# One order for all engines over eight attention groups, PSUM banks from a table, and a second norm by halves

## The diff under test

- The order of every engine and of the loads is written out, stage call by stage call, for all eight groups, in place of head, loop and drain. TensorE's former waits inside the stages become `after_...` calls between them.
- Each use of PSUM has its bank in a table (`K_BANK`, `Q_BANK`, `V_BANK`, `S_BANK`, `T_BANK`, `PV_BANK`, `O_BANK`), all eight banks being one pool.
- The largest V scale is found after the first K terms and the product for it comes after the first unit of group 2.
- `keep_clock_up`: 8 products at the start (6 before), 2 ahead of the first K unit, none in group 1 (4 and 4 before), 7 around the second norm (7 before); they read `out_t` and not `out_t_pool`.
- The residual is loaded transposed into `out_t_pool`, where GpSimd's sum begins, and not added by a product with the identity.
- Group 7's values, inverse sums and normalisation go by pairs; group 6 is normalised on GpSimd. Three buffers for scaled outputs instead of two; the share of heads between ScalarE and VectorE stays.
- The sum before the second norm is in two banks, with statistics on each half; the first gate and up products take the two halves one after the other. `down_32` is cast tile by tile as its loads land, and the last chunk's products finish one half of the output first.
- x's second tile is loaded from ScalarE's queue; the gate load comes after all O loads, the up load after it.
- The last O cast stays on VectorE.

```diff
-CLOCK_START, CLOCK_FIRST, CLOCK_NORM, CLOCK_HALVES = 6, 4, 6, 1
+CLOCK_START, CLOCK_FIRST, CLOCK_NORM, CLOCK_HALVES = 8, 2, 6, 1
+SCALED_RING = 3
+K_BANK = [[3, 0], [3, 0], [3, 7], [6, 7], [7, 1], [7, 0], [0, 4], [7, 1]]
+Q_BANK = [[4, 2, 5, 1], [2, 5, 1, 7], [3, 0, 3, 5], [4, 6, 2, 6], [4, 2, 7, 5], [3, 1, 4, 1], [5, 2, 5, 3], [4, 2, 7, 0]]
+V_BANK = [5, 0, 5, 6, 0, 6, 0, 4]
...
 # loads (SyncE's queue)
-                load_v(0)
-                load_k(2)
-                load_q(2, 0)
-                load_q(2, 1)
-                load_v(1)
-                sp.dma_start(mask[:], causal).then_inc(d_mask, 16)
-                load_v(2)
...
-                sp.dma_start(x_res, x_own).then_inc(d_own, 16)
-                sp.dma_start(up_16[:], wu).then_inc(d_up, 16)
-                load_o(LAST - 1)
-                load_o(LAST)
-                sp.wait_ge(q_cast, of_q_cast(GROUPS - 1, PAIRS - 1))
-                sp.dma_start(gate_16, wg).then_inc(d_gate, 16)
+                load_k(2)
+                load_table(mask[:], causal, d_mask)
+                load_q(1, 0)
+                load_k(3)
+                load_q(1, 1)
+                load_v(0)
+                load_q(2, 0)
+                load_k(4)
+                load_v(1)
...
+                load_table(out_t_pool[:].rearrange("p (c t) -> p c t", c=KT), x_own, d_own)
...
+                load_o(5)
+                load_v(7)
+                load_o(6)
+                load_o(7)
+                load_gate()
+                load_table(up_16[:], wu, d_up)
+                load_down(4, 7)
...
 # TensorE, start
-                k_unit(0, 0)
-                k_unit(0, 1)
-                pe.wait_ge(m_chain, 4)
-                pe.matmul(ps_pv[:, 0:P], ones[:], v_diag[:], start=True, stop=True).then_inc(m_mm, 1)
-                for h in range(HPG):
-                    q_unit(0, h)
-                k_unit(1, 0)
-                k_unit(1, 1)
-                pe.wait_ge(ln_32, TILES)
-                keep_clock_up(ps_s[1], CLOCK_FIRST)
-                q_unit(1, 0)
-                q_unit(1, 1)
-                v_unit(0)
-                q_unit(1, 2)
-                q_unit(1, 3)
-                keep_clock_up(ps_s[1], CLOCK_FIRST)
-                k_unit(2, 0)
-                k_unit(2, 1)
-                scores(0)
+                keep_clock_up(7, CLOCK_FIRST)
+                k_unit(0, 0)
+                q_unit(0, 0)
+                q_unit(0, 1)
+                k_unit(0, 1)
+                after_rows(0)
+                q_unit(0, 2)
+                after_k(0, 0)
+                k_unit(1, 0)
+                after_k(0, 1)
+                k_unit(1, 1)
+                q_unit(0, 3)
+                after_k(1, 0)
+                k_unit(2, 0)
+                largest()
+                after_largest()
+                k_unit(2, 1)
+                after_q(0, 1)
+                q_unit(1, 0)
...
+                q_unit(1, 3)
+                after_q(0, 0)
+                after_q(1, 0)
+                scores(0)
+                after_rows(1)
+                k_unit(3, 0)
...
 # TensorE, drain and norm
-                pe.matmul(sum_bank[:], ident[:], x_res, start=True, stop=False)
-                for h in range(HPG):
-                    output(LAST, h)
...
+                transposes(7, 0)
+                after_output(4, 1)
+                values(6)
+                after_output(5, 0)
+                output(5, 3)
+                after_transposes(7, 0)
+                values(7, 0)
+                after_output(5, 1)
+                transposes(7, 1)
+                after_transposes(6, 0)
+                output(6, 0)
...
+                sum_of(0)
+                sum_of(2)
+                sum_of(1)
+                after_output(7, 3)
+                keep_clock_up(4, CLOCK_NORM)
+                columns_2(0)
+                columns_2(1)
+                after_output(6, 1)
+                keep_clock_up(3, CLOCK_HALVES)
...
 # the second norm's statistics (VectorE)
-                statistics(TILES, [sum_bank[:]])
+                    for i in range(2):
+                        dve.wait_ge(f_x2, i + 1)
+                        dve.bn_stats(bn[:, TILES + i, :], sum_banks[i][:, 0:HALF]).then_inc(ln_bn, 1)
+                    dve.wait_ge(ln_bn, TILES + 2)
+                    dve.bn_aggr(mv[:, TILES, :], bn[:, TILES:TILES + 2, :].rearrange("p n s -> p (n s)")).then_inc(ln_mv, 1)
...
 # exponentials start on a block as soon as its maximum is there (ScalarE)
-                    act.wait_ge(s_least, of_block(g, j, 1))
                     for b in range(2):
+                        act.wait_ge(s_least, of_block(g, j, b))
...
 # the residual starts GpSimd's sum
-                pool.memset(out_t_pool[:], 0.0).then_inc(o_zero, 1)
                 pool.memset(out_t[:], 0.0).then_inc(o_zero, 1)
...
                     if n:
                         pool.wait_ge(o_sum, n)
+                    else:
+                        pool.wait_ge(d_own, 16)
```

More of the change, by code:

```diff
@@ L41 @@
 LAST = GROUPS - 1
[L43 to L48, removed]
+VECTOR_HEADS = [
[3 rows of a table added]
+SCALED = [
+    (0, 2), (1, 2), (2, 2), (3, 2), (4, 2), (5, 2), (6, 0), (6, 1),
+    (6, 2), (7, 1)]
+SUMMED = 9
 TINY = 1e-30
@@ L56 @@
 HALF = HID // 2
-DOWN_LOADS = [[slice(2 * c, 2 * c + 2) for c in part] for part in (range(4), range(4, 7))]
-DOWN_LOADED = sum(len(part) for part in DOWN_LOADS)
-DOWN_LAG = 1
+DOWN_LOADED = 7
 DOWN_EARLY = 4
@@ new lines, in _ @@
+                statistics_2()
+                normed_rest(0)
+                normed_rest(1)
+                hidden(0)
+                hidden_lo(0)
+                hidden(1)
+                hidden(2)
+                hidden_lo(1)
+                hidden(3)
+                hidden_lo(2)
+                hidden_lo(3)
+                hidden(4)
+                hidden(5)
+                hidden_lo(4)
+                hidden(6)
+                hidden_lo(5)
+                hidden_lo(6)
+                hidden(7)
@@ L972, in _ @@
[L972 to L982 removed]
+                rope_even_queries(4)
@@ L1273, in gate_up @@
                         for part, done in ((xn2_hi, ln_hi), (xn2_lo, ln_lo)):
-                            pe.wait_ge(done, TILES + 2)
-                            for w, bank, _ in weights:
-                                products(w, bank, 0, part)
+                            for i in range(2):
+                                pe.wait_ge(done, TILES + i + 1)
+                                for w, bank, _ in weights:
+                                    for k in (2 * i, 2 * i + 1):
+                                        pe.matmul(bank[:, 0:OWN], w[:, 0, k, :], part[:, k, :], start=k == 0 and part is xn2_hi,
+                                                  stop=k == KT - 1 and part is xn2_lo)
                     for w, bank, done in weights:
@@ L1283, in gate_up, with down_end @@
                         mm.then_inc(done, 1)
+                def down_end(c):
+                    for i, bank in enumerate(y_banks):
+                        for part, done in ((h_hi, f_hi), (h_lo, f_lo)):
+                            pe.wait_ge(done, c + 1)
+                            mm = pe.matmul(bank[:, 0:HALF], part[c % H_RING][:, 0:OWN], down_32[:, MT - 1, i * HALF:(i + 1) * HALF],
+                                           start=False, stop=part is h_lo)
+                        mm.then_inc(f_y_mm, 1)
                 def down(c):
@@ new lines, in _ @@
+                v_unit(0)
+                after_q(1, 2)
+                after_k(3, 0)
+                scores(1)
+                after_k(3, 1)
+                k_unit(4, 0)
+                after_q(2, 0)
+                q_unit(2, 2)
+                after_v(0)
+                q_unit(2, 3)
+                after_scores(1, 0)
+                k_unit(4, 1)
+                after_scores(0, 0)
+                q_unit(3, 0)
+                after_scores(1, 1)
+                q_unit(3, 1)
+                after_q(2, 1)
@@ new lines, in _ @@
+                after_v(2)
+                scores(2)
+                after_q(3, 2)
+                q_unit(4, 1)
+                after_v(1)
+                k_unit(5, 1)
+                after_k(5, 0)
+                q_unit(4, 2)
+                after_q(3, 3)
+                v_unit(3)
+                after_scores(2, 1)
+                q_unit(4, 3)
+                after_q(4, 0)
+                values(0)
+                after_scores(2, 0)
+                transposes(1, 0)
+                after_v(3)
@@ new lines, in _ @@
+                after_q(4, 1)
+                scores(3)
+                after_k(5, 1)
+                output(0, 0)
+                after_transposes(1, 0)
+                q_unit(5, 0)
+                after_q(4, 2)
+                transposes(1, 1)
+                after_transposes(0, 1)
+                q_unit(5, 1)
+                after_values(0)
+                q_unit(5, 2)
+                after_scores(3, 0)
```

(128 more changed lines are left out.)

1143 lines of the change are left out of this document (620 added, 523 removed), and 3 rows, old and new, of the table VECTOR_HEADS.

## What the kernel has to compute

```python
def attn(h):                                   # h: (4, 256, 512), layernormed
    q = h @ dequant(q_codes, q_scales)         # 32 heads of 128, codes - 8, a scale per 128 rows
    k = h @ dequant(k_codes, k_scales)         # 8 KV heads
    v = h @ dequant(v_codes, v_scales)
    q, k = rope(q), rope(k)
    p = softmax(q @ k.T / sqrt(128) + causal)  # 4 query heads share a KV head
    return (p @ v) @ dequant(o_codes, o_scales)

x = x + attn(layernorm(x))
n = layernorm(x)
x = x + (silu(n @ W_gate.T) * (n @ W_up.T)) @ W_down.T    # width 1792
```

## Where the time went without the edit

| | |
|---|---|
| median of 3 runs | 144.85 us (143.6 to 145.03) |
| the profiled execution's own time | 145.0 us |
| its span on the slowest core (core 1) | 143.0 us |
| spans of the eight cores | 139.0 to 143.0 us |
| mean granted clock of TensorE on core 1 | 0.964 |
| busy: TensorE, weight loads, VectorE, ScalarE, GpSimd | 125.3, 110.1, 102.1, 97.2, 84.5 us |
| chain that ended last, by engine | TensorE 42%, GpSimd 28%, issue 11%, VectorE 9%, DMA 4%, ScalarE 4% |
| read from memory | 30.18 MB, 213 GB/s over the span |

### Profiler output for the unedited kernel

The page is one execution under the profiler, slowest core; times in us unless marked ns, Lnnn a source line. Parts: engine busy times, 40 slices in busy tenths (PEclk is TensorE's granted clock), DMA queues, the critical chain, the costliest instruction groups (busy, mean ns, idle before and its releaser), DMA issues.

```text
span 143.0 us, 3724 instructions; the slowest of 8 cores (139.0 to 143.0 us)
## 1 busy us (share of the span) xinstructions
PE 125.3 (88%) x1306; PEld 110.1 (77%) x1306; DVE 102.1 (71%) x354; ACT 97.2 (68%) x244; POOL 84.5 (59%) x99
## 2 busy tenths in 40 slices
PE   5925997699987998999997999999679999999991
PEld 4623977479676887988986988988459896999991
DVE  0375797755895979999999999998592965342342
ACT  3059393266969899899998899694975896423240
POOL 3023059996785993995996995995763705900000
PEclk9995599999999999999999999999986999999999
DMA  4999999999999999999896499996981000000002
GB/s 113 204 240 300 320 305 338 285 302 346 311 338 318 278 363 269 317 283 273 275 287 215 160 230 317 281 343 220 275 333 52 5 0 0 5 2 5 0 0 73
DMA packets 8801, 30.67 MB, mean 215 GB/s; under 512 B 1104, under 2 KB 2000, under 8 KB 7504
## 3 DMA queue, kind: packets, MB, share of 16 engines
q1 hardware_dynamic: 8208, 30.15, 68.4%
q10 hardware_dynamic: 576, 0.30, 0.8%
HBM read 30.18 MB, written 0.26 MB: 213 GB/s over the span
## 4 chain that ended last, share of the span: by engine, by line
PE 42%; POOL 28%; issue 11%; DVE 9%; DMA 4%; ACT 4%; DVEq 0%; SPq 0%; POOLq 0%; ACTq 0%
PE ps_u L1265 9%; PE ps_u L1139 6%; POOL roped L886 5%; POOL turn L894 5%; POOL roped L898 4%; POOL prob L905 4%; DMA x_all<-x 4%; PE ps_s L1074 3%; POOL turn_k L875 3%; PE ps_u L1051 3%; PE ps_pv L1296 3%; PE ps_s L1296 2%; PE ps_u L1036 2%; PE ps_u L1152 2%; PE ps_u L1004 2%
## 5 line engine op out<-in xcount | busy, mean ns | idle before, releaser
L709 DVE SCALAR_TENSOR_TENSOR raw<-ps_u,unit_scale,raw 128x128 f32<-128x128 f32 x87 | 24.8, 342 | 2.7 <-ACT raw L413 2.0
L647 DVE SCALAR_TENSOR_TENSOR out_t<-ps_u,out_scale_m,out_t 128x128 f32<-128x128 f32 x84 | 22.9, 342 | 1.2 <-PE ps_u L1139 1.2
L1139 PE MATMUL ps_u<-heads_hi,wo 128*128 128x128 f16 x124 | 16.5, 223 | 1.4 <-ACT v_sb L376 1.2
L1036 PE MATMUL ps_u<-xn_hi,wq 128*128 128x128 f16 x116 | 16.2, 228 | 0.4 <-ACT wq L390 0.4
L1139 PE MATMUL ps_u<-heads_lo,wo 128*128 128x128 f16 x124 | 16.4, 222 | 0.0
L1036 PE MATMUL ps_u<-xn_lo,wq 128*128 128x128 f16 x116 | 16.1, 227 | 0.0
L905 POOL TENSOR_SCALAR prob<-prob,rinv 128x128 f32<-128x128 f32 (+1 forms) x24 | 9.7, 424 | 10.4 <-DVE rinv L730 8.4
L390 ACT ACTIVATE wq<-q_codes 128x1024 f16<-128x1024 int32 x15 | 15.5, 1059 | 0.0
L1139 PEld LDWEIGHTS ps_u<-heads_hi,wo 128*128 128x128 f16 x124 | 12.3, 100 | 3.0 <-issue 2.6
L428 ACT ACTIVATE prob<-prob,least 128x128 f32<-128x128 f32 (+1 forms) x32 | 14.2, 446 | 0.6
L1051 PE MATMUL ps_u<-wv,xn 128*128 128x128 f32 x112 | 14.0, 278 | 0.0
(11 more groups left out here) (147 smaller groups left out, 339.9 us busy)
## 6 DMA issues: line engine op xcount, KB each, us to landing
q_codes<-qc SPq DMA_DIRECT2D x16, 512.0 KB, 12.8
o_codes<-oc SPq DMA_DIRECT2D x8, 1024.0 KB, 8.8
v_codes<-vc SPq DMA_DIRECT2D x8, 512.0 KB, 13.4
k_codes<-kc SPq DMA_DIRECT2D x8, 256.0 KB, 11.5
down<-wd SPq DMA_DIRECT2D x7, 256.0 KB, 7.9
up<-wu SPq DMA_DIRECT2D x1, 1792.0 KB, 13.5
q_codes<-wg SPq DMA_DIRECT2D x1, 1792.0 KB, 12.7
x_all<-x SPq DMA_DIRECT2D x2, 256.0 KB, 4.6
```

The costliest lines, as they stand in the source:

```text
L647: dve.scalar_tensor_tensor(out=out_t[:, c, :], in0=out_bank(g, h)[:, kcols(c)], scalar=out_scale_m[:, c, HPG * g + h:HPG * g + h + 1], in1 ...
L709: dve.scalar_tensor_tensor(out=row, in0=halves_of(q_bank(g, h)[:, kcols(k)]), scalar=unit_scale[:, g, 1 + h, k:k + 1], in1=row, op0=ALU.mu ...
L1036: mm = pe.matmul(halves_of(q_bank(g, h)[:, kcols(k)]), wq[g % RING][:, h, k, :], halves_of(part[:, k, :])[:, :, 0:EARLY], start=part is xn ...
L1139: mm = pe.matmul(halves_of(out_bank(g, h)[:, kcols(c)]), wo[n][:, h, kcols(c)], part[n][:, h // 2, :, h % 2, :], start=part is heads_hi, s ...
```

## Expected

TensorE was taken to bound the kernel, with short spells in which another engine holds it. The terms 3.0 + 1.0 + 0.9 + 0.5 - 1.0 = 4.4 us gave 140.5 us, range 137.0 to 144.5.

## Timing with the edit

Change in run time: -5.7%.

| | before | after |
|---|---|---|
| median | 144.63 us | 136.49 us |
| ratio, 95% interval | | 0.943 (0.938 to 0.948) |
| the profiled execution's own time | 145.0 us | 137.01 us |
| its span on the slowest core | 143.0 us (core 1) | 135.2 us (core 0) |
| busy: TensorE, VectorE, ScalarE, GpSimd | 125.3, 102.1, 97.2, 84.5 us | 121.8, 101.8, 95.8, 86.7 us |

The kernel is 8.1 us faster, nearly twice what was forecast. All ratios leave out executions in which one die was held back by a lower clock, the medians beside them do not, and for the last two experiments few others were to be had, so they are told from single times and from the cores at the higher clock.

A forecast was written before the change was run, and what follows sets the result against it.

The forecast's parts named there:

- In the middle there is little to win.: Middle, read from 60 to 70 us: TensorE is busy 9.77 of 10 us, so no gain was counted there.
- VectorE at 9.75 of 10 us as a sign of no slack: Middle, 60 to 70 us: VectorE busy 9.75 of 10 us; no slack to absorb work done early, so start counted half.
- Start, 3.0 us from dropped fillers and filled idle time: Start: 2.37 us idle from 20 to 30 us plus two filler runs, 6.2 us together, counted half: 3.0 us gain.
- Drain, 1.0 us from work staggered by pair and filled with output products: Drain, 102 to 108 us: TensorE idles 1.78 us behind the last two groups' exponentials and normalisations; 1.0 us gain.
- Identity product, 0.9 us: End of attention: the product adding the residual, 0.91 us on the chain, goes as x_own starts GpSimd's sum; 0.9 us gain.
- Norm by halves, 0.5 us: Second norm, bridged by 2.59 us of fillers: statistics by halves and an earlier first gate product take 0.5 us off.
- Interleaving, 1.0 us against: All queues: they interleave more finely, so each wait that ends late holds all behind it; 1.0 us loss.
- The way to 147 us, gate and up weights too late: Feed-forward: weights queue behind last O load; cast slipping some 10 us, with middle stalls, gives 147 us; slower by over 1%: 0.11.

The follow-up runs named there:

- the last two experiments: Transposes later in the old-order kernel with fillers out, banks pooled, residual moved: 144.36 us; transposes two stages earlier in the kernel after: 141.46 and 141.96 us.

## Afterwards

### Why the prediction was wrong: the gain lay in the waits of the middle

The forecast was 140.5 us, 137.0 to 144.5; measured were 136.49 us (before 144.63), a ratio of 0.943 (0.938 to 0.948). The direction held; the size was half of what came.

Useful work below is TensorE's products, each counted with the spacing at which it is issued back to back (0.056 us for an f16 product of 128 columns); what TensorE takes beyond that is its loss.

**Main cause.** The new order of the engines, with the loads laid out for it, takes TensorE's waits out of the attention part. From 15 to 75 us of useful work TensorE lost 5.8 us before, 3.1 us of it ahead of transposes and 2.3 us ahead of output products, and 0.4 us in all after (medians of eight cores). In the old order TensorE came to a group's transposes 4.6 us of work after that group's scores (groups 2 to 5), while maxima, exponentials, inverse sums and normalisation were through 5.2 to 6.1 us after them; the transposes began 0.05 us after the normalisation, on every core. The new plan puts 7.8 to 13.2 us of other work between the two (groups 2 to 6), and the normalisation ends 0.14 to 5.04 us ahead of the transposes. GpSimd in the old loop shows the chain (start, duration, line, operation; in brackets idle time and what ended it):

```profile
start us, us, engine line op out<-in xcount [idle before <-releaser]
...
63.56 1.28 POOL L898 TENSOR_TENSOR roped<-roped,turn 128x512 f32<-128x512 f32 x1
66.48 1.62 POOL L905 TENSOR_SCALAR prob<-prob,rinv 128x128 f32<-128x128 f32 x4 [1.65 <-DVE rinv L730]
68.07 1.28 POOL L875 TENSOR_TENSOR turn_k<-raw_k,rope_tk 128x512 f32<-128x512 f32 x1
```

It has roped by 64.84 us and stands 1.65 us for the inverse sums; only then come the four normalisations that the transposes wait for. That the order brings it is shown by leaving the rest in place. With the fillers out, the banks pooled and the residual in GpSimd's sum, but the old order, the kernel took 144.24 us (0.998 of before). With the new loads alone it took 161.4 us, with the new order of the engines and the old loads 167.7 and 168.0 us, so the two are needed together. And from 50 to 75 us of work every kernel with the old order of the engines took 27.3 to 28.2 us and both with the new one 24.6 to 25.2 us, the one with the old loads too, on its cores at full clock.

Which single part of the order does it stays open. With the transposes (and ScalarE's copies of them) alone moved 0.9 us of work later in the old loop the normalisation was through 0.7 to 1.5 us ahead of them, and the kernel still took 144.36 us: TensorE now waited 2.5 us for ScalarE's O cast. So the distance of the transposes was the wait that one saw, and not the only one that held the loop. With the transposes of five groups moved 0.9 to 2.1 us of work earlier the new kernel took 141.46 and 141.96 us and lost 5 of its 8 us, part of it to banks that were still being read. The exponentials by block, the third buffer for scaled outputs and the last group's work by pairs were not tried apart from the order; ScalarE's idle time ahead of exponentials from 35 to 101 us was 0.6 us before (core 1), so the first can have given little.

**"In the middle there is little to win."** This step of the forecast failed, and it is the one that halved it. I read it from one stretch, 60 to 70 us, with TensorE busy for 9.77 of 10 us. Each f16 product there is shown with 0.22 us, but the next is issued 0.056 us later, so the shown time of the last product covers the first 0.17 us of every wait behind it. Counted by what TensorE issued, the work from 15 to 75 us, which ran from about 35 to 101 us before, took 65.8 us before and 60.4 us after: 5.4 us from a stretch for which I had counted none. Here the Trainium skill would have warned: its page "Perfetto Trace Analysis", section "Identifying the Most-Contended Engine", says that the busy share of matmuls is no good measure of how near TensorE is to its limit, and names the share of peak arithmetic and the busy share of weight loads instead. The trace bears that out in direction: weight loads were busy for 42.9 of the 50 us from 50 to 100 us before and 45.1 us after, while products show 47.9 and 49.3 us.

**VectorE at 9.75 of 10 us as a sign of no slack.** This was wrong too. With 32 of its accumulations cut to 2 columns (43.4 us busy for 47.4 us between 50 and 100 us) the old kernel ran at 0.998 of before (0.992 to 1.003). Here a busy share near one said that the engine's work fitted the time, not that the time came from it.

**Start, 3.0 us from dropped fillers and filled idle time.** This term failed too. By 15 us of useful work before and after are level, 23.9 and 23.8 us, so it came to 0.1 us: TensorE's loss there is 8.9 and 8.8 us. Taking both runs of fillers out of the old kernel gave nothing (1.002, 0.997 to 1.006): they stood where TensorE would have waited, and without them it was at the lower clock for 8.9 us of the attention part in place of 6.8 us. What the new start does is to feed the others. Before, on core 1:

```profile
core 1: us, PE busy (x) PEld busy (x) DVE busy (x) ACT busy (x) POOL busy (x), PEclk, DMA share, GB/s
12.00:50.00 38.00, 33.34 (x320) 28.67 (x320) 28.39 (x102) 25.78 (x64) 26.41 (x28) 0.93 0.99 313
50.00:100.00 50.00, 47.88 (x552) 42.90 (x552) 47.42 (x179) 44.24 (x112) 40.12 (x45) 1.00 0.89 273
```

and after, on core 0:

```profile
12.00:50.00 38.00, 32.75 (x323) 28.29 (x322) 32.89 (x110) 28.15 (x69) 29.56 (x31) 0.84 1.00 307
50.00:100.00 50.00, 49.25 (x560) 45.11 (x558) 47.35 (x181) 47.99 (x127) 44.00 (x51) 1.00 0.74 251
```

By 50 us VectorE has done 4.5 us more of its work (32.9 for 28.4), GpSimd 3.2 and ScalarE 2.4 us. The next 15 us of TensorE's work take 15.3 us in place of 17.5; these 2.2 us are part of the 5.4 us above, and that the early work of the others brings them is an inference which no run shows by itself.

**Drain, 1.0 us from work staggered by pair and filled with output products.** TensorE's waits there shrank as forecast, the size was low; that the staggering does it was not tried apart: the 5 us of work from 75 to 80 us took 6.7 us before and 5.0 us after, 1.7 us.

**Identity product, 0.9 us.** The product that added the residual is gone from TensorE, but with it, the fillers and the old banks gone from the old kernel no gain in time shows (0.998). In the new kernel the last output product comes 7.6 us earlier than before, counted from the first K product, and the sum behind it then takes longer (3.3 us for 2.7 us to its last product), as GpSimd's last addition ends late: on core 0 two products of the sum are issued 0.58 us apart there, and 0.11 us elsewhere.

**Norm by halves, 0.5 us.** The second norm's statistics on halves gave what was forecast: from the last sum product to the first gate product 3.8 us for 4.3 us. The sum's longer end took it back, so that the whole stretch from the last output to the first gate product went from 7.0 to 7.1 us.

**Interleaving, 1.0 us against.** The cost of one late wait holding all behind it didn't come: TensorE has one wait, of 0.6 us, between 40 and 95 us (core 0).

Added up: 0.1 us up to 15 us of work, 5.4 up to 75, 1.7 up to 80 and 0.1 from there to the first feed-forward product, sum and norm included, make 7.3 us. The median of the eight cores' spans fell by 7.2 us, from 139.8 to 132.6 us, and the kernel's time, that of the slowest core, by 8.1 us.

**The way to 147 us, gate and up weights too late.** The up weights' load was issued at 93.1 us and landed 18.1 us later, at 111.2 us; their first product ran at 113.0 us (core 0). It held with 1.8 us to spare. The loads were the riskiest part of the change in another way: with the old loads the new kernel took 167.7 us or more, with the new ones the old kernel 161.4 us.

### What to carry to other kernels

In a software pipeline over engines that work in order, compare for each dependent pair of stages the work that stands between them on the bounding engine with the time that the chain through the other engines takes, as their own orders make it; where it is less, the bounding engine waits, and here neither more banks (1 us) nor a lighter VectorE (nothing) helped. Relieve one such pair alone and the wait may go to the next. Count the bounding engine's useful issues over time, not its busy share. Lay out the orders of engines and loads and the table of banks together: the parts tried alone here gave 1 us at most, and either order without the other cost 17 to 24 us.

### What was not expected of the hardware

- Keep-busy products and their absence cost about the same: without the eight products of group 1 the old kernel took the same time (1.002), though TensorE was at the lower clock for 8.9 us of the attention part (mean of eight cores), and for 6.8 us with them. In the kernels before and after, eight cores each, TensorE's clock fell to its lower level on all but one core, for 3.4 to 13.6 us of that part. In the kernel after the granted clock was 0.53 from 20 to 30 us on core 0, after TensorE had idled 2.45 us of the 8 us before, and core 3, at full clock throughout, had a span of 131.8 us for core 0's 135.2 us.
- The waits on TensorE kept their size to a hundredth of a microsecond while they changed their place: between 30 and 50 us of useful work 1.04 us ahead of outputs and 0.62 us ahead of transposes with the old banks, 0.00 and 1.65 us with the pooled ones (fillers out and residual moved as well). The Trainium skill's page "Perfetto Trace Analysis", section "Matmuls", advises to rotate independent matmul groups through different PSUM banks; here the table was drawn so that by the trace of before every bank is free at least 0.89 us ahead of need, the waits ahead of outputs went, the waits ahead of transposes grew, and the kernel gained 0.7% (0.993, 0.988 to 0.998).
